# A four-layer transformer block on eight cores: from whole stages to two interleaved token halves

## Chip, cores and metric

The kernel runs on the 8 cores of one Trainium2 chip, one batch element a core, with no exchange between cores. The metric is the device time of the slowest core in microseconds. Engines are named as in the profile: PE (TensorE), ACT (ScalarE), DVE (VectorE), POOL (GpSimd), SP (which issues the DMAs).

## What is computed

Each core has `x` (256 tokens of 256 numbers), a conditioning vector of 256 and a context of 77 tokens of 192. Four layers follow one another. Each is, with its own weights and details:

```
h = norm(x) * (1 + scale) + shift          # scale, shift from cond
x = x + attention(h, h) @ Wo + b            # self: 16 heads
h = norm(x) * (1 + scale) + shift
x = x + attention(h, context) @ Wo + b      # cross: 77 keys
h = norm(x) * (1 + scale) + shift
x = x + gelu(h @ W1 + b1) @ W2 + b2         # layer 1: (h@A + a) * gelu(h@B + b)
```

Heads are 64 wide in layers 0 and 1 ("big"), 16 wide in layers 2 and 3. Layer 0 rotates queries and keys by sine and cosine tables (rope).

## The kernel before

There are 12 stages, layer by layer `self`, `cross`, `ff`. Every product runs in half precision in three matmuls (function `product`, high x high, high x low, low x high, lines L564 to L566): ACT writes the high part of a result as it leaves PSUM, and DVE the low part (the result less the high part). Weights come in chunks of 128x1024 through five staging slots; ACT splits off the high part (L928) and POOL the low part (L1472), or POOL multiplies a modulation chunk by the condition (L1482) and DVE sums it (L1303). Everything that waits for PSUM takes turns in a ring of 7 banks; the eighth holds the output of attention.

A stage covers all 256 tokens. A unit of self-attention is one head with both token tiles (scores 128 x 512), of cross-attention two heads. In step `s` of a stage an engine issues its part for unit `s` and for units some steps back: scores (PE) and row maxima (DVE L1261) and exponentials (ACT L1024) at `s`, transposition of the probabilities (PE L816) 3 steps later, their high and low parts (ACT L1032, DVE L1100) 4, the weighing of values (PE) 5, division by the sums (DVE L1276, L1282) 6, transposition of the heads (PE L852) 7, their split 8, and their share of the output projection 9 steps later:

```
TURN, SPLIT_TURNED, WEIGH, DIVIDE, TURN_HEADS, SPLIT_HEADS, OUT = 3, 4, 5, 6, 7, 8, 9
```

`st.fill` lays projections of the same or the next stage into steps. After the last step all outputs are added to `x` (L1297), then come the norm of both tiles (statistics on DVE L1103, L1112, L1117, a power on POOL L1494, the normalisation on DVE L1122, transposition on PE L666, scale and shift on DVE L1131 and ACT L938, splits L945, L1138), and the opening projections of the next stage. POOL adds the output bias to `x` beforehand (L1501). PE issues filler matmuls of zeros at the stage boundaries (`keep_clock`, L654), their numbers from the table `IDLE`. An ff stage projects eight tiles, two at a time, applies the activation (ACT L1013, twice: once to the high part in SBUF and once back to PSUM), and projects out token tile by token tile. Each engine issues its own instructions in the order of its loops and waits on semaphores.

## Time and profile before

| | |
|---|---|
| median of 3 runs | 493.58 us (488.48 to 498.84) |
| the profiled execution | 483.21 us |
| its span, slowest core | 481.4 us (cores 475.4 to 481.4) |
| mean granted TensorE clock, slowest core | 0.908 |
| DVE busy | 332.4 us (69%), 760 instructions |
| ACT busy | 282.9 us (59%), 658 instructions |
| POOL busy | 183.1 us (38%), 118 instructions |
| PE matmuls | 371.8 us (77%), 3868 instructions |

The span runs from the first to the last instruction of one core in one profiled execution; the time holds what lies around it too. Spans of matmuls overlap each other, so PE's busy time is above what it needs.

### The profile page before, as it was taken

To read this page: it belongs to the slowest core of one execution; us is meant where nothing else is said; L and a number is where in the kernel's file an instruction comes from. 1 tells how busy PE (TensorE), PEld (TensorE's weight loads), DVE (VectorE), ACT (ScalarE), POOL (GpSimd) and SP (SyncE) were. 2 spreads that over 40 slices of the span, in tenths; PEclk is the share of its full clock that TensorE was granted. 3 is DMA by queue.
4 is the path that set the end of the run, shared out by engine and by line. 5 is a ranking of instruction groups with operands and counts; after the bars stand their busy time and mean duration, and the time that the engine had idled before them with its cause. 6 is when DMAs were issued, how large, how long until landed. Compare 5 with 4: busy or idle time off the path is not lost.

```text
span 481.4 us, 10070 instructions; the slowest of 8 cores (475.4 to 481.4 us)
## 1 busy us (share of the span) xinstructions
PE 371.8 (77%) x3868; PEld 287.1 (60%) x3868; DVE 332.4 (69%) x760; ACT 282.9 (59%) x658; POOL 183.1 (38%) x118
## 2 busy tenths in 40 slices
PE   2688799768696599997859797676769777777866
PEld 1445466645585467775749686565456566664645
DVE  3757977857875457777687467899586359985843
ACT  1536678524827389993464547755282847863834
POOL 1737667312904539781530232560130330701010
PEclk9879989989889899999778899799785999897999
DMA  7944455310330507760210305400120213000000
GB/s 164 270 150 131 133 143 164 100 56 1 95 125 7 180 13 219 223 204 15 57 45 1 121 1 168 152 1 1 25 75 1 99 13 132 1 3 0 3 1 23
DMA packets 13479, 39.90 MB, mean 83 GB/s; under 512 B 1483, under 2 KB 4472, under 8 KB 13432
## 3 DMA queue, kind: packets, MB, share of 16 engines
q1 hardware_dynamic: 13432, 39.25, 27.4%
q8 instruction: 32, 0.52, 0.5%
q14 instruction: 15, 0.12, 0.1%
HBM read 38.99 MB, written 0.26 MB: 82 GB/s over the span
## 4 chain that ended last, share of the span: by engine, by line
PE 40%; DVE 32%; ACT 19%; issue 4%; DMA 2%; POOL 2%; SPq 0%; DVEq 0%; ACTq 0%; POOLq 0%
PE bank L564 11%; PE bank L566 10%; PE bank L565 10%; ACT probs L1024 6%; DVE turned L1100 5%; DVE neg_max L1261 5%; PE bank L816 3%; DVE keys L1148 3%; PE bank L731 2%; ACT turned L1032 2%; DVE mod_raw L1303 2%; DMA vec<-in_vectors 2%; ACT tall L1013 2%; ACT ff_w L928 2%; ACT bank L1013 2%
## 5 line engine op out<-in xcount | busy, mean ns | idle before, releaser
L1024 ACT ACTIVATE probs<-bank,neg_max 128x256 f32<-128x256 f32 (+1 forms) x256 | 85.2, 418 | 48.0 <-DVE neg_max L1261 47.3
L1261 DVE TENSOR_REDUCE neg_max<-bank 128x2 f32<-128x512 f32 (+1 forms) x96 | 58.8, 614 | 25.1 <-PE bank L566 24.1
L1100 DVE TENSOR_TENSOR turned<-bank,turned 128x512 f16<-128x512 f32 (+1 forms) x96 | 64.9, 676 | 14.6 <-ACT turned L1032 13.9
L816 PE MATMUL bank<-ident,probs 128*128 128x128 f32 (+1 forms) x384 | 65.0, 299 | 5.4 <-DVE turned L1100 3.4
L1494 POOL TENSOR_TENSOR rstd<-var_eps,minus_half 128x2 f32<-128x2 f32 (+1 forms) x15 | 9.7, 646 | 147.2 <-DVE var_eps L1117 147.2
L1032 ACT CAST turned<-bank 128x512 f16<-128x512 f32 (+1 forms) x96 | 57.1, 607 | 8.1 <-PE bank L816 8.1
L1472 POOL TENSOR_TENSOR self_w<-staging,self_w 128x1024 f16<-128x1024 f32 x18 | 39.0, 2167 | 47.5 <-ACT self_w L928 47.0
L816 PEld LDWEIGHTS bank<-ident,probs 128*128 128x128 f32 (+1 forms) x384 | 47.8, 158 | 13.3 <-issue 10.5
L1472 POOL TENSOR_TENSOR cross_w<-staging,cross_w 128x1024 f16<-128x1024 f32 (+1 forms) x21 | 43.8, 2085 | 29.3 <-ACT cross_w L928 28.6
L1472 POOL TENSOR_TENSOR ff_w<-staging,ff_w 128x1024 f16<-128x1024 f32 x18 | 38.4, 2132 | 32.4 <-ACT ff_w L928 31.9
L938 ACT ACTIVATE hidden<-bank,shift,gain 128x128 f32<-128x128 f32 x24 | 10.9, 455 | 66.0 <-PE bank L666 65.8
L1100 DVE TENSOR_TENSOR tall<-bank,tall 128x256 f16<-128x256 f32 (+2 forms) x55 | 25.4, 473 | 22.2 <-ACT bank L1013 18.2
L564 PE MATMUL bank<-keys,queries 64*128 64x256 f16 (+1 forms) x128 | 36.7, 286 | 5.1 <-issue 4.1
L564 PE MATMUL bank<-values,turned 128*128 128x65 f16 (+1 forms) x256 | 25.0, 184 | 16.4 <-DVE turned L1100 16.1
L566 PE MATMUL bank<-keys,queries 64*128 64x256 f16 (+1 forms) x128 | 36.8, 287 | 0.0
L565 PE MATMUL bank<-keys,queries 64*128 64x256 f16 (+1 forms) x128 | 36.6, 286 | 0.0
L564 PEld LDWEIGHTS bank<-values,turned 128*128 128x128 f16 x256 | 22.0, 98 | 20.7 <-DVE turned L1100 18.9
L564 PE MATMUL bank<-hidden,ff_w 128*128 128x128 f16 (+1 forms) x112 | 25.1, 250 | 5.2 <-DVE hidden L1138 5.2
L564 PE MATMUL bank<-hidden,self_w 128*128 128x128 f16 (+1 forms) x112 | 25.7, 252 | 4.1 <-DVE hidden L1138 4.1
L666 PE MATMUL bank<-ident,hidden 128*128 128x128 f32 x48 | 10.1, 324 | 22.5 <-DVE hidden L1122 13.8
L928 ACT CAST self_w<-staging 128x1024 f16<-128x1024 f32 x20 | 21.3, 1064 | 8.6 <-DMA staging<-in_w 8.5
L564 PE MATMUL bank<-values_c,turned 77*128 77x65 f16 (+1 forms) x128 | 15.8, 195 | 13.0 <-DVE turned L1100 11.4
(196 smaller groups left out, 1248.0 us busy)
## 6 DMA issues: line engine op xcount, KB each, us to landing
staging<-in_w SPq DMA_DIRECT2D x58, 512.0 KB, 4.6
staging<-in_mod_w SPq DMA_DIRECT2D x11, 512.0 KB, 4.3
rows<-in_out_b SPq DMA_DIRECT2D x12, 128.0 KB, 4.5
x<-in_x SPq DMA_DIRECT2D x1, 256.0 KB, 2.9
staging<-in_w SPq DMA_DIRECT2D x1, 256.0 KB, 5.9
out_dram<-x SPq DMA_DIRECT2D x2, 128.0 KB, 1.7
cond<-in_cond SPq DMA_DIRECT2D x1, 128.0 KB, 3.9
cos_t<-in_cos_t SPq DMA_DIRECT2D x1, 128.0 KB, 7.7
```

The lines of the kernel that those rows point to most:

```text
L564: nc.tensor.matmul(o, left[HI], right[HI], start=start, stop=False)
L565: nc.tensor.matmul(o, left[HI], right[LO], start=False, stop=False)
L566: return nc.tensor.matmul(o, left[LO], right[HI], start=False, stop=stop)
L816: last = nc.tensor.transpose(g[0:n, i * N + qt * P:i * N + (qt + 1) * P], probs[:, ring, at:at + n], ident[:])
L928: nc.scalar.copy(chunk_out(c, HI), staged(c)).then_inc(weights_high, 1)
L1013: last = nc.scalar.activation(to[:, cut], bank(st, what)[:, cut], func, bias=col(f"ff_b1_{st.layer}", 2 * i + j))
L1024: last = nc.scalar.activation(probs[:, ring, r * w:(r + 1) * w], bank(st, ("scores", u))[:, r * w:(r + 1) * w], ACT.Exp, bias=neg_max[:, m ...
L1032: nc.scalar.copy(turned[0:n, (st.unit0 + u) % TURNED, HI], bank(st, ("turn", u))[0:n])\
L1100: return nc.vector.tensor_tensor(o, src, high, ALU.subtract)
L1148: nc.vector.tensor_scalar(key_store(st)[:, h, :, 0:st.width], tile, col("mask", h % st.hpt), None, ALU.mult).then_inc(keys_placed, 1)
L1261: nc.vector.tensor_reduce(neg_max[:, (st.unit0 + u) % 4, 0:rows_n], s, AXX, ALU.max, negate=True)\
L1472: nc.gpsimd.tensor_tensor(chunk_out(c, LO), staged(c), chunk_out(c, HI), ALU.subtract)\
```

## The change

All stages run in two halves of 128 tokens, and one table of steps (`STEPS`) holds the order of everything on all engines, across stages. A unit of self-attention is now two heads with one token tile, of cross-attention four heads with one; there are 8 and 4 units for each half. In a layer that begins at step `base`, self half 0 starts at `base`, self half 1 at `base` + 8, cross half 0 at `base` + 17 (+ 18 in layer 0), cross half 1 at `base` + 25 (+ 26), and the next layer at `base` + 42 (+ 43). Norm, projections, activation and output of each half have steps of their own, in the gaps of this table. The lags are 2, 3, 4, 5 and 6 steps; the division of a pair stands in the step of its weighing, and the split of the heads in the step of their transposition. Projections work on 128 tokens and up to four tiles of output. In layers 0 and 1 the scores of two units are issued together, alternating between rows 0 to 63 and 64 to 127. The activation of a plain ff stage is made once, in PSUM, and copied to the high part. The ring has 6 banks, and each token half has an output bank. The filler matmuls are left out but for the first eight. The power and the bias addition run once for each half.

```diff
-RING = 7
-OUT_BANK = 7
+RING = 6
+OUT_BANK = 6
...
-TURN, SPLIT_TURNED, WEIGH, DIVIDE, TURN_HEADS, SPLIT_HEADS, OUT = 3, 4, 5, 6, 7, 8, 9
+TURN, SPLIT_TURNED, WEIGH, TURN_HEADS, OUT = 2, 3, 4, 5, 6
...
+FIRST = 5
+CROSS0, CROSS1 = (18, 17, 17, 17), (26, 25, 25, 25)
+FF_GATED = [("gate", 0), ("gate", 1), ("up", 0), ("up", 1)]
+FF_PLAIN = [("f", 0), ("f", 1)]
+
+BASE = [FIRST]
+for _layer in range(1, LAYERS):
+    BASE.append(BASE[-1] + CROSS1[_layer - 1] + 17)
+N_STEPS = BASE[-1] + CROSS1[-1] + 15
...
+LOADS = [
+    {-2: [("w", 0, 5)], 0: [("w", 0, 6)], 1: [("w", 0, 7)], 2: [("mod", 0, 1)],
+     **{3 + c: [("w", 1, c)] for c in range(8)}, **{11 + c: [("w", 2, c)] for c in range(4)},
+     16: [("mod", 1, 0)], 18: [("mod", 1, 1)], 20: [("mod", 1, 2)], 22: [("w", 3, 0)], 23: [("w", 3, 1)],
+     27: [("w", 3, 2)], 29: [("w", 3, 3)], 31: [("w", 3, 4)], 33: [("w", 3, 5)]},
+    {0: [("w", 3, 6)], 1: [("w", 3, 7)], **{2 + c: [("w", 4, c)] for c in range(8)},
+     **{10 + c: [("w", 5, c)] for c in range(6)}, 16: [("mod", 2, 0)], 18: [("mod", 2, 1)], 20: [("mod", 2, 2)],
+     23: [("w", 6, 0)], 27: [("w", 6, 1)]},
+    {0: [("w", 7, 0)], 2: [("w", 7, 1)], 4: [("w", 7, 2)], **{6 + 2 * c: [("w", 8, c)] for c in range(4)},
+     16: [("mod", 3, 0)], 18: [("mod", 3, 1)], 20: [("mod", 3, 2)], 23: [("w", 9, 0)], 27: [("w", 9, 1)]},
+    {0: [("w", 10, 0)], 2: [("w", 10, 1)], **{4 + 2 * c: [("w", 11, c)] for c in range(4)}},
+]
...
+def plan_steps():
+
+    steps = [Step() for _ in range(N_STEPS)]
+
+    for layer in range(LAYERS):
+        own, cross, ff = STAGES[3 * layer:3 * layer + 3]
+        base, c0, c1 = BASE[layer], BASE[layer] + CROSS0[layer], BASE[layer] + CROSS1[layer]
+        half_starts = ((own, 0, base), (own, 1, base + 8), (cross, 0, c0), (cross, 1, c1))
+        for st, tok, first in half_starts:
+            for u in range(st.units):
+                at = first + u
+                if st.kind == "self" and st.big:
+                    steps[at].scores += [(st, u, tok), (st, u + 1, tok)] if u % 2 == 0 else []
+                else:
+                    steps[at].scores.append((st, u, tok))
+                steps[at].soft.append((st, u, tok))
+                steps[at + TURN].turn.append((st, u, tok))
+                if st.kind == "cross" or u % 2:
+                    j = u if st.kind == "cross" else u // 2
+                    steps[at + WEIGH].weigh.append((st, j, tok))
+                    if st.big or j == 3:
+                        steps[at + TURN_HEADS].turn_heads.append((st, j if st.big else 0, tok))
+                        steps[at + OUT].out.append((st, j if st.big else 0, tok))
+
+        o, p = c0 + 9, c1 + 9
+        names = FF_GATED if layer == 1 else FF_PLAIN
+
+        for new, tok, out_at in ((cross, 0, base + 13), (cross, 1, base + 21), (ff, 0, o), (ff, 1, p)):
+            steps[out_at + 1].collect.append((STAGES[new.index - 1], tok))
+            steps[out_at + 2].norm.append((new, tok))
+        steps[o + 2].last += [(ff, (n, i, 0)) for n, i in names]
+        steps[p + 2].last += [(ff, (n, i, 1)) for n, i in names]
+        steps[o + 5].last.append((ff, ("out", 0)))
+        steps[p + 4].last.append((ff, ("out", 1)))
+        steps[o + 6].collect.append((ff, 0))
+        steps[p + 5].collect.append((ff, 1))
+        if ff.following:
+            new = ff.following
+            steps[o + 7].norm.append((new, 0))
+            steps[p + 6].norm.append((new, 1))
+            if new.big:
+                for at, found in ((o + 8, [("q", 0, 0), ("k", 0, 0)]), (p + 2, [("v", 0, 0)]),
+                                  (p + 4, [("q", 1, 0), ("k", 1, 0), ("v", 1, 0)]),
+                                  (p + 6, [("k", 0, 1), ("v", 0, 1)])):
+                    steps[at].last += [(new, x) for x in found]
...
+            fill(own, s0=[("k", 1, 1)], s2=[("v", 1, 1)], s4=[("q", 0, 1)], s6=[("q", 1, 1)])
+            fill(cross, s9=[("kc", 0)], s10=[("kc", 1)], s12=[("vc", 0)], s14=[("vc", 1)])
...
+def products_at(step):
+
+    made = [(st, ("scores", u, tok)) for st, u, tok in step.scores]
+    made += [(st, ("h", tok, d)) for st, tok in step.norm for d in range(DT)]
+    made += [(st, ("turn", u, tok)) for st, u, tok in step.turn]
+    made += step.fill
+    made += [(st, ("heads", j, tok)) for st, j, tok in step.weigh]
+    made += [(st, ("ot", m, tok)) for st, m, tok in step.turn_heads]
+    made += [(st, ("out", tok)) for st, m, tok in step.out if m == (3 if st.big else 0)]
+    return made + step.last
...
+            def scores_of_two(st, u, tok):
+
+                both = u, u + 1
+                wait_queries_keys(st, u, tok)
+                for v in both:
+                    wait_bank(st, ("scores", v, tok))
+                rows = [slice(0, 64), slice(64, P)]
+                for hh in range(2):
+                    t = u + hh
+                    for n, (a, b) in enumerate(((HI, HI), (HI, LO), (LO, HI))):
+                        for r, v in zip(rows, both):
+                            last = nc.tensor.matmul(bank(st, ("scores", v, tok))[:, hh * N:(hh + 1) * N],
+                                                    queries[r, a, t, tok_cut(tok)], keys[r, t, b],
+                                                    start=n == 0, stop=n == 2)
+                            if hh == 1 and n == 2:
+                                last.then_inc(product_made, 1)
...
+            for step in STEPS:
+                if len(step.scores) == 2:
+                    scores_of_two(*step.scores[0])
+                elif step.scores:
+                    scores(*step.scores[0])
+                for st, tok in step.norm:
+                    turn_hidden(st, tok)
+                for st, u, tok in step.turn:
+                    turn(st, u, tok)
+                for st, what in step.fill:
                     project(st, what)
-                for s in range(st.steps):
-                    if s < st.units:
-                        scores(st, s)
-                    if 0 <= s - TURN < st.units:
-                        turn(st, s - TURN)
-                    for what in st.fill.get(s, []):
-                        project(*owned(STAGES, st, what))
-                    for j in pairs_at(st, s, WEIGH):
-                        weigh_values(st, j)
-                    for t in tiles_at(st, s, TURN_HEADS):
-                        turn_heads(st, t)
-                    for t in tiles_at(st, s, OUT):
-                        project_out(st, range(TT), [t])
-                if st.kind == "ff":
-
-                    for tok in range(TT):
-                        project_out(st, [tok], range(FT))
-                for t in range(st.nt) if st.kind != "ff" else []:
-                    if not any(t in tiles_at(st, s, OUT) for s in range(st.steps)):
-                        project_out(st, range(TT), [t])
-                for following, what in st.gap:
-                    project(following, what)
+                for st, j, tok in step.weigh:
+                    weigh_values(st, j, tok)
+                for st, m, tok in step.turn_heads:
+                    turn_heads(st, m, tok)
+                for st, m, tok in step.out:
+                    project_out(st, range(2 * m, 2 * m + 2), tok)
+                for st, what in step.last:
+                    project(st, what)
...
+            for g, step in enumerate(STEPS):
+                if g in TABLES:
+                    nc.scalar.activation(table_warm[:], minus_half[:, 0:1], TABLES[g])
+                for st, u, tok in step_at(g - 1).turn:
+                    high_turned(st, u, tok)
+                for st, tok in step.norm:
+                    high_hidden(st, tok)
+                before = step_at(g - 1)
+                for st, what in before.fill + before.last:
                     project(st, what)
+                for st, u, tok in step.soft:
+                    exponentials(st, u, tok)
+                for st, m, tok in step.turn_heads:
+                    high_heads(st, m, tok)
+                for c in step.chunks:
+                    if c[0] == "w":
+                        high_weights(c)
...
+            for g, step in enumerate(STEPS):
+                before = step_at(g - 1)
+                for st, tok in step.collect:
+                    add_out(st, tok)
+                    if st.following:
                         wait_taken(dve, st, ("out", tok))
+                        stats(st.following, tok)
+                        mean_var(st.following, tok)
+                        add_eps(st.following, tok)
+                for st, u, tok in step.soft:
+                    maxima(st, u, tok)
+                for st, tok in step.norm:
+                    hidden_of(st, tok)
+                for st, u, tok in before.turn:
+                    low_turned(st, u, tok)
+                for st, tok in step.norm:
+                    low_hidden(st, tok)
+                for st, tok in step.collect:
+                    if st.following:
+                        normalise(st.following, tok)
+                for st, what in before.fill + before.last:
+                    project(st, what)
+                for st, j, tok in step.weigh:
+                    invert_sums(st, j, tok)
+                    divide_heads(st, j, tok)
+                for st, m, tok in step.turn_heads:
+                    low_heads(st, m, tok)
+                for st, h in step.place:
+                    place_keys(st, h)
...
+                    for j in range(4):
+                        cut = slice(j * P, (j + 1) * P)
+                        last = nc.scalar.activation(bank(st, what)[:, cut], bank(st, what)[:, cut], func,
+                                                    bias=col(f"ff_b1_{st.layer}", 4 * i + j))
                     last.then_inc(act_made, 1)
-
-            def exponentials(st, u):
-
-                act.wait_ge(max_made, st.unit0 + u + 1)
-                rows_n = TT * st.heads
+                    act.wait_ge(act_made, PLAIN.index((st.index, what)) + 1)
+                    nc.scalar.copy(activated(i, tok, HI), quarters(bank(st, what)[:])).then_inc(act_high, 1)
```

## Rows read from the trace of the kernel before

**Rows 1.** The page, busy time of each engine: us, share of the span, instructions
```profile
PE 371.8 (77%) x3868; PEld 287.1 (60%) x3868; DVE 332.4 (69%) x760; ACT 282.9 (59%) x658; POOL 183.1 (38%) x118
```

**Rows 2.** Busy time by stretch; the first number is its length, PEclk the granted clock
```profile
32.60:84.10 51.50, 45.13 (x365) 28.87 (x364) 39.95 (x72) 35.74 (x68) 34.28 (x18) 0.89 0.44 132
84.10:116.10 32.00, 24.95 (x276) 19.19 (x275) 22.78 (x55) 11.44 (x27) 8.16 (x6) 0.95 0.20 61
...
128.50:173.90 45.40, 34.47 (x331) 27.35 (x332) 25.63 (x69) 24.60 (x55) 17.08 (x11) 0.89 0.32 101
173.90:211.60 37.70, 37.70 (x381) 27.75 (x380) 27.27 (x51) 36.10 (x69) 29.82 (x14) 1.00 0.62 182
211.60:236.40 24.80, 18.55 (x243) 15.50 (x241) 16.69 (x42) 11.33 (x28) 13.53 (x8) 0.86 0.25 76
252.20:296.50 44.30, 38.86 (x405) 33.69 (x404) 26.53 (x73) 22.25 (x49) 9.78 (x8) 0.92 0.14 41
296.50:329.70 33.20, 23.68 (x281) 19.96 (x278) 31.13 (x55) 21.90 (x48) 15.59 (x7) 0.90 0.31 106
329.70:349.20 19.50, 13.29 (x157) 9.31 (x156) 12.81 (x43) 6.93 (x19) 1.97 (x2) 0.82 0.12 20
360.40:398.50 38.10, 29.92 (x310) 23.48 (x309) 19.64 (x60) 20.38 (x47) 8.60 (x7) 0.85 0.17 42
398.50:425.60 27.10, 22.01 (x269) 18.78 (x266) 25.26 (x51) 21.77 (x46) 8.52 (x4) 0.94 0.13 52
425.60:444.00 18.40, 13.12 (x157) 9.33 (x156) 11.42 (x39) 7.24 (x19) 1.97 (x2) 0.81 0.00 1
444.00:452.90 8.90, 6.69 (x98) 5.68 (x96) 7.96 (x27) 8.13 (x33) 0.00 (x0) 1.00 0.01 2
452.90:481.40 28.50, 19.39 (x222) 14.79 (x220) 13.51 (x41) 13.10 (x34) 1.97 (x2) 0.99 0.03 11
```

**Rows 3.** Timeline of layer 3, self to cross: start us, us, operation, idle before
```profile
424.93 0.69 DVE L1261 TENSOR_REDUCE neg_max<-bank 128x2 f32<-128x512 f32 x1 [0.46 <-PE bank L566]
...
435.38 0.76 DVE L1297 TENSOR_TENSOR x<-bank,x 128x256 f32<-128x256 f32 x2 [1.43 <-PE bank L566]
...
437.44 0.71 POOL L1494 TENSOR_TENSOR rstd<-var_eps,minus_half 128x2 f32<-128x2 f32 x1 [18.77 <-DVE var_eps L1117]
...
443.96 0.48 DVE L1261 TENSOR_REDUCE neg_max<-bank 128x4 f32<-128x308 f32 x1 [0.68 <-PE bank L566]
```

**Rows 4.** Groups by line and shape: count, busy us and mean ns, idle before
```profile
L1261 DVE TENSOR_REDUCE neg_max<-bank 128x2 f32<-128x512 f32 x64 | 43.8, 685 | 20.3 <-PE bank L566 19.9
...
L1100 DVE TENSOR_TENSOR turned<-bank,turned 128x512 f16<-128x512 f32 x64 | 43.4, 678 | 9.0 <-ACT turned L1032 8.8
...
L1472 POOL TENSOR_TENSOR ff_w<-staging,ff_w 128x1024 f16<-128x1024 f32 x18 | 38.4, 2132 | 32.4 <-ACT ff_w L928 31.9 <-POOL ff_w L1472 0.5
...
L1013 ACT ACTIVATE tall<-bank,vec 128x256 f16<-128x256 f32 x24 | 10.5, 514 | 1.1 <-PE bank L566 1.1
```

**Rows 5.** Timeline of DVE, layer 1 cross norm, two like operations
```profile
228.10 0.44 DVE L1138 TENSOR_TENSOR hidden<-hidden 128x256 f16<-128x256 f32 x1 [0.35 <-ACT hidden L945]
228.95 2.08 DVE L1138 TENSOR_TENSOR hidden<-hidden 128x256 f16<-128x256 f32 x1 [0.41 <-ACT hidden L945]
```

**Rows 6.** The filler matmuls, grouped
```profile
L654 PE MATMUL bank<-zeros 128*128 128x512 f16 x62 | 20.0, 470 | 0.0
```

**Rows 7.** Timeline of PE, layer 3, granted clock at the low level
```profile
434.22 0.42 PE L566 MATMUL bank<-self_w,tall 128*128 128x256 f16 x1
434.43 0.42 PE L564 MATMUL bank<-self_w,tall 128*128 128x256 f16 x1
```

**Rows 8.** Timeline of PE, scores of layer 0, clock at the high level
```profile
68.19 0.27 PE L566 MATMUL bank<-keys,queries 64*128 64x256 f16 x1
68.30 0.27 PE L564 MATMUL bank<-keys,queries 64*128 64x256 f16 x1
```

1298 lines of the change are left out of this document (562 added, 736 removed).

## The prediction

> **What bounds the kernel now.** No engine bounds it as a whole. The page's first part gives the matmul row 371.8 us of 481.4, but matmul spans overlap there, and DVE, whose spans don't, 332.4 us, 69% [rows 1]. If DVE were the limit the kernel would take about 340 us, so at least 140 us are waiting. To see where, I took the start of every row maximum (`neg_max`, one for each attention unit) from DVE's timeline and cut the span there. Between the first and the last maximum of a stage, attention runs; from the last maximum of a stage to the first of the next it drains, projects out, normalises and projects again [rows 2]. The reader should see two regimes. In the four self-attention stretches one engine is nearly full: layer 0 DVE 40.0 and the matmul row 45.1 of 51.5 us, layer 1 ACT 36.1 of 37.7, layer 2 DVE 31.1 of 33.2, layer 3 DVE 25.3 of 27.1. In the stretches between them it isn't: from self to cross 32.0, 24.8, 19.5 and 18.4 us, 94.7 together, DVE busy 63.7; from cross to the next layer 45.4, 44.3 and 38.1, and 28.5 to the end, 156.3 together, DVE busy 85.3. So 251 us, over half of the span, go by with DVE 59% busy. The four cross stretches, what lies between these rows, take 48.3 us (12.4, 15.8, 11.2, 8.9), and 32.6 us pass ahead of the first maximum.
>
> Layer 3 shows what such a gap is made of [rows 3]: last maximum 424.93, the output added to x at 435.38 after PE had made DVE wait 1.43 us, the power on POOL at 437.44, the first cross maximum at 443.96. That is 19.0 us of one chain in which each engine works once and hands on, 10.5 us of it draining the pipeline (the output follows its scores by up to 9 steps), 8.6 us norm and projection, and nothing of another stage lies beside it.
>
> **The change part by part.** The profiled execution took 483.21 us, 1.8 more than its span; the sum is made on it. The three timed runs have a median of 493.58, 2.1% above it, so I scale the result by 1.021.
>
> *Cross half 0 under the self drain.* The table starts the four units of cross half 0 at step 17 or 18 while self half 1, whose last unit is at 15, drains up to step 22. Half of the 48.3 us of the cross stretches [rows 2] stops being time of its own: 24 us off.
>
> *Self to cross.* The gap is now one half's chain. Operations on both halves shrink: the add is 0.76 us for two, so about 0.4 for one, and the normalisations likewise [rows 3]; the drain has 6 steps of lag in place of 9. By itself that chain is about 13 us in layer 3. But DVE has to do the other half's work in it: 3 units of drain and 4 cross units are seven low parts at 0.68 us, 4 maxima at 0.48 [rows 3, 4], six divisions with reciprocals at 0.4, a norm of some 2.4, key placing and low parts of queries some 3: 14.9 us. With 85% of it busy, 17.5 us; layer 2 has three modulation sums more (19.5), layer 1 wide projections (20.5), layer 0 the rotations (23.5). Together 81 for 94.7: 14 us off.
>
> *Cross to the next layer.* Layer 2 as the pattern. Drain and norm of half 1, 11.5 us (the 19.0 of [rows 3] less projection, scores and the shrinkage above); wait behind half 0's projection, which stands ahead of half 1's turns in PE's order, 4; the two activation sets of one half, 5.1 (four of 128 columns and a copy each; 0.51 us for one of 256 columns [rows 4] bounds four narrow ones at 2.1 from above and 1.0 from below); low part 0.7; the second half of the out projection 1.5; add 0.45; norm chain 3.9; keys, placing and scores 3.5. That is 31 for 38.1. Layer 1's gated form 36 for 44.3, layer 0 32 for 45.4 (its POOL and DVE work on the modulations moves away from the norm), and the tail, without next projections, 25 for 28.5. Together 124 for 156.3: 32 us off. What is late next here is this same chain of half 1; half 0 only hides work, it cannot shorten it.
>
> *What is absorbed.* Half 0's drain, norm (2.4 us of DVE) and first query tiles now run in the full self stretches. In layer 1 ACT is full, but four fills of projections are left there where nine were, which gives the time back in part (+2); layer 2 loses its modulation sums to the cross stage (0); layer 3 +2; layer 0, where rotations go by halves, +3; and the head has three rotations ahead of the first score where it had two, +2. Sum +9.
>
> *Matmuls.* Projections go from 256 moving columns to 128, with twice the weight loads. Columns are the same, and the opening tiles of before already run that way; I take 0. Element counts of ACT and DVE splits stay. The plain FF activation is made once and copied instead of made twice: four narrow ones and a copy for four of 256 columns, +1 us a layer on ACT, within the 5.1 above. 15 powers and 12 bias additions on POOL become 24 each; a power can queue behind a weight chunk of 2.13 us [rows 4] just when a norm waits, and DVE's half-precision operation beside POOL can take 2.08 us in place of 0.44 [rows 5]. I put that into the next term.
>
> *One order for two streams.* Each engine issues the table in order, so a stall of a norm (PE waits in `turn_hidden` and again for `hidden`) holds the other half's turns, scores and maxima behind it. PE waits some 1 to 2 us at each of 24 half norms; where DVE and ACT have queued work it costs nothing, where not all of it. 0 to 24 us; I take 6, as each wait has about 1.4 us of maxima and low parts beside it.
>
> *Shorter lags and a ring of six.* `invert_sums` now waits for `weigh_values` of its own step, and in steps with two fills the bank for `heads` is released only by that step's exponentials. A maximum, its exponentials and 48 weighings in a row are then some 4 us per two units where 4.9 are available, so only crowded steps of layers 0 and 1 suffer: 0 to 12 us, I take 5, since after the first eight steps few have fills.
>
> *Clock.* 62 filler matmuls go [rows 6]. They are 13 us of issue inside waits, so nothing is gained; they may have kept the clock. At the low level (1.2 GHz) six 256-column matmuls step by 0.21 us, at the high one (2.4 GHz) by 0.11 [rows 7, 8]. The self-to-cross gap of layer 1, with no filler, is at 0.86, and layer 3's, with five, at 0.81 [rows 2]: fillers made little difference there, and after the change PE has fewer long waits but no full stretches in the gaps. From -4 to +25; I take +4.
>
> *Sum.* -24 - 14 - 32 + 9 + 6 + 5 + 4 = -46: 483.2 - 46 = 437, DVE then 76% busy. Scaled by 1.021: 446 us.
>
> *Two row groups at once.* `scores_of_two` alternates matmuls on rows 0 to 63 and 64 to 127 into two banks. Before, one such matmul of 256 columns begins every 0.11 us [rows 8], 192 of them a layer in layers 0 and 1, 21 us each. I count no gain in the sum: layer 1 is held by ACT. If pairs ran together 21 us of PE's time would go, and of it what layer 0 waits for PE in its first steps, about 5 us. The Trainium skill (TensorEngine Tiling, Key Properties) says that different row tiles can execute in parallel, and that a change of tiling mode drains the engine; the first would give that rival, the second speaks for pairing too, since there are half as many changes. No row of before shows two groups in turn.
>
> **The rivals.** (1) *The halves hold each other.* If the table's order makes most of the overlap nominal, half of the 70 us of the first three terms is lost: 483.2 - 35 + 24 = 472, or 482 scaled. For it: POOL, PE and DVE all wait in a norm, and three of four gaps have only DVE's 11 to 17 us to lay beside. Against: the parts come from different stages and wait for different engines. (2) *The overlap is clean*: the small terms stay near their lower ends, 483.2 - 70 + 9 = 422, 431 scaled. (3) *Row groups in parallel*, 5 below the forecast: 432, 441 scaled. (4) *Slower: the clock.* The gaps and cross stretches are to last about 229 us after the change (81 + 24 + 124), with PE issuing in bits. If it stays at the low level in nearly all of them, some 110 us of issue time there double; PE then is the engine that both streams share, and more than half of it shows: +70, 507, 518 scaled. It decides against the change once more than about two thirds of these stretches (now a third or less) are at the low level. For it: gaps end at 0.5 already, fillers are gone. Against: waits of 5 us and more are what the change breaks up. (5) *It doesn't do what it says*: weights come too late for the earlier projections and steps wait for chunks. Chunks keep their rate of one a step in layers 0 and 1 and POOL its 2.1 us each; this would show as 480 to 490.
>
> **How the numbers follow.** Forecast 0.52, clean 0.12, row groups 0.06, held 0.14, chunks 0.04, clock 0.12. Forecast, clean and row groups all lie more than 2% below 493.6 (below 483.7), and of the held and chunk cases about half: faster 0.79, same 0.09, slower 0.12. Two per cent is about what a measurement of this kernel can tell from no change. Range: the forecast's terms give 431 to 470 scaled; to leave out no more than 2 in 10 it reaches down to 422 and up over the held case to 488.
>
> **What would show it.** After: DVE at 74 to 78% of the span, distance from last self maximum to first maximum of cross half 1 17 to 24 us with four narrow maxima inside it, the tail 25 us, self stretches within 3 us of now, granted clock 0.85 to 0.92. The forecast is wrong if self stretches grow by more than 3 us each (lags, ring), if maxima of cross half 0 come bunched behind `hidden` waits, or if the clock falls below 0.8.

## The result, and the profile after

The changed kernel takes 580.9 us (median of 4, 577.4 to 582.9) against 494.2 for the kernel before (4 runs, 488.5 to 498.8): ratio 1.196, 95% interval 1.188 to 1.204. Some executions of each kernel are a few per cent slower, with a lower granted clock on some of the cores; the ratios here and below leave them out, which puts the kernel before at about 486 us here. It is a fifth slower where I forecast 10% faster, and outside my range.

The page after, span and busy time of each engine, is the counterpart of [rows 1]. DVE is busy 12 us more and ACT 8; the span is 97 us longer, so most of the 97 us are waiting.

```profile
span 578.5 us, 10436 instructions; the slowest of 8 cores (570.3 to 578.5 us)
PE 389.6 (67%) x4006; PEld 300.4 (52%) x4006; DVE 344.3 (60%) x784; ACT 290.6 (50%) x681; POOL 188.3 (33%) x139
```

Busy time by stretch after, cut at row maxima as in [rows 2]: in turn self, self to cross half 1, cross half 1 (layers 0 and 1 only here), cross to next.

```profile
34.20:112.40 78.20, 48.42 (x446) 33.20 (x446) 44.33 (x89) 37.77 (x72) 34.45 (x20) 0.83 0.35 97
112.40:158.30 45.90, 32.55 (x340) 26.25 (x341) 31.79 (x64) 17.91 (x45) 19.27 (x12) 0.81 0.23 72
158.30:167.70 9.40, 3.65 (x39) 3.12 (x37) 4.25 (x11) 5.08 (x16) 4.07 (x4) 1.00 0.06 11
167.70:221.60 53.90, 38.13 (x398) 30.64 (x397) 27.87 (x55) 23.92 (x54) 10.65 (x10) 0.81 0.13 41
221.60:264.70 43.10, 32.08 (x429) 25.50 (x426) 29.05 (x59) 37.67 (x72) 30.57 (x16) 0.96 0.63 169
264.70:300.30 35.60, 27.61 (x326) 24.26 (x327) 22.65 (x51) 16.31 (x43) 15.13 (x9) 0.76 0.26 72
300.30:306.30 6.00, 3.61 (x39) 3.08 (x38) 4.22 (x11) 3.40 (x15) 0.55 (x1) 1.00 0.00 0
306.30:364.30 58.00, 41.18 (x404) 34.50 (x403) 25.87 (x75) 21.42 (x55) 6.66 (x8) 0.75 0.10 29
364.30:400.10 35.80, 25.83 (x285) 16.71 (x283) 31.30 (x68) 26.17 (x57) 18.25 (x11) 0.93 0.40 104
400.10:427.40 27.30, 15.34 (x171) 12.40 (x172) 21.33 (x57) 11.60 (x33) 7.51 (x5) 0.69 0.14 39
...
434.10:481.30 47.20, 29.92 (x284) 24.85 (x283) 19.94 (x55) 20.08 (x52) 6.66 (x8) 0.75 0.17 40
481.30:515.40 34.10, 27.32 (x273) 17.48 (x271) 29.10 (x67) 25.58 (x55) 14.10 (x8) 0.89 0.06 17
515.40:538.10 22.70, 14.59 (x171) 11.85 (x172) 15.70 (x52) 11.16 (x34) 1.27 (x2) 0.75 0.01 1
...
545.10:578.50 33.40, 20.23 (x216) 17.26 (x214) 11.26 (x30) 13.25 (x36) 1.79 (x3) 0.78 0.03 9
```

Added up (layer 2's and 3's cross half 1 are 6.7 and 7.0 us):

| stretch | before | my sum | after |
|---|---|---|---|
| head | 32.6 | 34.6 | 34.2 |
| four self | 149.5 | 161.5 | 191.2 |
| self to last cross maximum | 143.0 | 105 | 160.6 |
| cross to next, and tail | 156.3 | 124 | 192.5 |

"My sum" puts 2 of the absorbed work on the head, 7 of it and the 5 for lags on self; 10 more for order and clock had no place. Nothing became shorter. The self stretches are 42 us longer with little more work in them: layer 0's DVE is busy 44.3 us now and was 40.0, but its stretch went from 51.5 to 78.2.

The boundary of layer 2 (layers count from 0) shows the mechanism. I call it a hold: one half's instruction waits, and everything of the other half behind it in the same engine's order waits too. "Drain" is what follows the last scores of a half up to its output in x. DVE's timeline after (start us, us, operation, idle before it and what ended it): the last cross maximum of half 1, and how its drain goes on.

```profile
433.59 0.48 DVE L1253 TENSOR_REDUCE neg_max<-bank 128x4 f32<-128x308 f32 x1
...
436.24 1.13 DVE L1129 TENSOR_TENSOR hidden<-hidden 128x256 f16<-128x256 f32 x1 [0.16 <-ACT hidden L940]
...
446.40 0.23 DVE L1271 TENSOR_TENSOR heads<-bank,recips 128x64 f32<-128x64 f32 x1
...
448.59 0.42 DVE L1113 TENSOR_TENSOR x<-bank,x 128x256 f32<-128x256 f32 x1 [1.97 <-PE bank L590]
...
450.55 0.41 DVE L1106 TENSOR_SCALAR hidden<-x,mv,rstd 128x256 f32<-128x256 f32 x1 [0.66 <-POOL rstd L1441]
...
450.87 0.17 DVE L1265 RECIPROCAL recips<-bank 128x4 f32<-128x4 f32 x1
...
454.98 0.42 DVE L1113 TENSOR_TENSOR x<-bank,x 128x256 f32<-128x256 f32 x1 [1.69 <-PE bank L590]
```

PE's timeline over the same time (the first matmul of some of its blocks), and behind it the last two exponentials of half 1 on ACT:

```profile
437.42 0.23 PE L588 MATMUL bank<-hidden,ff_w 128*128 128x128 f16 x1 [2.54 <-DVE hidden L1129]
...
441.74 0.61 PE L830 MATMUL bank<-ident,probs 128*77 128x128 f32 x4
...
445.70 0.27 PE L588 MATMUL bank<-ff_w,tall 128*128 128x256 f16 x1
...
448.32 0.17 PE L588 MATMUL bank<-values_c,turned 77*128 77x17 f16 x1
...
451.36 0.65 PE L875 MATMUL bank<-ident,heads 128*128 128x128 f32 x2
...
453.44 0.37 PE L588 MATMUL bank<-cross_w,tall 128*128 128x256 f16 x1 [1.43 <-DVE tall L1089]
```

```profile
432.98 0.97 ACT L1027 ACTIVATE probs<-bank,neg_max 128x77 f32<-128x77 f32 x4 [2.02 <-DVE neg_max L1253]
...
436.11 0.96 ACT L1027 ACTIVATE probs<-bank,neg_max 128x77 f32<-128x77 f32 x4
```

Read them together. Half 1's row maxima are done by 434.1, its third unit's probabilities by 434.0 and its fourth's by 437.1. PE stands 2.54 us for half 0's `hidden`, makes half 0's feed-forward projections, and only at 441.74 turns the third unit's probabilities, 7.8 us after they were ready. Half 0's output projection at 445.70 stands ahead of half 1's last weighing at 448.32, and on DVE the whole norm of half 0 (448.59 to 450.96) ahead of the division at 450.87. Half 1's x is added at 454.98, 21.4 us after its last maximum; before, the x of both halves came 10.5 us after it (359.95 to 370.44). Half 0 gained nothing by going first: the next layer's first scores need both.

### The profile page after: what moved, and what is told of

It reads as the page before. It is cut to its first block, busy times and chain, and to the rows that moved or that the text cites. A ratio compares the mean times of both kernels' runs of the same rounds, so it can differ in the third digit from the quotient of the medians.

```text
span 578.5 us, 10436 instructions; the slowest of 8 cores (570.3 to 578.5 us)
## 1 busy us (share of the span) xinstructions
PE 389.6 (67%) x4006; PEld 300.4 (52%) x4006; DVE 344.3 (60%) x784; ACT 290.6 (50%) x681; POOL 188.3 (33%) x139
## 4 chain that ended last, share of the span: by engine, by line
PE 36%; DVE 32%; ACT 19%; issue 6%; DMA 3%; POOL 3%; SPq 1%; DVEq 0%; ACTq 0%; POOLq 0%
PE bank L588 10%; PE bank L590 9%; PE bank L589 9%; ACT probs L1027 5%; DVE neg_max L1253 4%; DVE turned L1089 4%; PE bank L764 2%; DVE mod_raw L1290 2%; ACT ff_w L925 2%; ACT turned L1035 2%; DVE tall L1089 2%; PE bank L816 2%; DVE hidden L1106 2%; DVE hidden L1129 2%; PE bank L830 2%
## 5 line engine op out<-in xcount | busy, mean ns | idle before, releaser
L830 PE MATMUL bank<-ident,probs 128*128 128x128 f32 (+1 forms) x384 | 68.1, 307 | 14.5 <-ACT probs L1027 9.6
L1441 POOL TENSOR_TENSOR rstd<-var_eps,minus_half 128x1 f32<-128x1 f32 x24 | 13.1, 548 | 196.7 <-DVE var_eps L1101 196.4
L1253 DVE TENSOR_REDUCE neg_max<-bank 128x2 f32<-128x512 f32 (+1 forms) x96 | 58.7, 613 | 26.8 <-PE bank L816 14.9
L830 PEld LDWEIGHTS bank<-ident,probs 128*128 128x128 f32 (+1 forms) x384 | 51.5, 163 | 27.5 <-issue 20.5
L1089 DVE TENSOR_TENSOR tall<-bank,tall 128x256 f16<-128x256 f32 (+1 forms) x50 | 25.3, 506 | 46.1 <-ACT tall L1019 24.0
L588 PE MATMUL bank<-hidden,ff_w 128*128 128x128 f16 x160 | 39.7, 270 | 15.6 <-DVE hidden L1129 15.6
L675 PE MATMUL bank<-ident,hidden 128*128 128x128 f32 x48 | 12.0, 335 | 43.5 <-DVE hidden L1106 32.7
L588 PE MATMUL bank<-hidden,self_w 128*128 128x128 f16 x160 | 36.0, 254 | 7.6 <-DVE hidden L1129 7.6
L589 PE MATMUL bank<-hidden,ff_w 128*128 128x128 f16 x160 | 39.7, 270 | 0.0
L590 PE MATMUL bank<-hidden,ff_w 128*128 128x128 f16 x160 | 39.6, 269 | 0.0
L589 PE MATMUL bank<-hidden,self_w 128*128 128x128 f16 x160 | 35.9, 254 | 0.0
L590 PE MATMUL bank<-hidden,self_w 128*128 128x128 f16 x160 | 35.8, 253 | 0.0
L1047 ACT CAST tall<-bank 128x256 f16<-128x256 f32 x34 | 12.7, 375 | 39.5 <-PE bank L875 39.5
L675 PEld LDWEIGHTS bank<-ident,hidden 128*128 128x128 f32 x48 | 5.9, 157 | 49.3 <-DVE hidden L1106 37.9
L764 PE MATMUL bank<-by_sin,rot_m 128*128 128x512 f32 (+1 forms) x28 | 16.9, 694 | 20.2 <-DVE by_sin L1161 20.1
```

Of the source, the lines that this page charges most:

```text
L588: nc.tensor.matmul(o, left[HI], right[HI], start=start, stop=False)
L589: nc.tensor.matmul(o, left[HI], right[LO], start=False, stop=False)
L590: return nc.tensor.matmul(o, left[LO], right[HI], start=False, stop=stop)
L675: nc.tensor.transpose(bank(st, ("h", tok, d))[:, 0:P], xn[:, tok, d], ident[:])\
L764: nc.tensor.matmul(g, rot_m[:], by_sin[:, rotation(st, group) % 2, 0:many * n], start=True, stop=True)\
L830: last = nc.tensor.transpose(g[0:n, i * P:(i + 1) * P], probs[:, ring, i * n:(i + 1) * n], ident[:])
```

## The experiments

The versions were timed in groups, each group on a chip of its own; the times are the slowest core's. Between groups a difference of a few microseconds is uncertain.

**Half 0's feed-forward moved behind half 1's drain.**

```
- steps[o + 2].last += [(ff, (n, i, 0)) ...]      steps[o + 5].last.append((ff, ("out", 0)))
+ steps[p + 1].last += [(ff, (n, i, 0)) ...]      steps[p + 3].last.append((ff, ("out", 0)))
- collect o + 6, norm o + 7, next q and k o + 8
+ collect p + 4, norm p + 5, next q, k and v p + 5
```

> The changed kernel, but half 0 of each ff stage is projected only once half 1 of the cross stage has drained (one step ahead of half 1's own ff projection), its output and the next norm following as late as they can. Theory H (a half's norm and wide projection stand in PE's order ahead of the other half's drain and hold it): each of the four stretches from cross to the next layer loses 4 to 8 us, 20 to 30 us off the 578. Theory O (overlap of the ff halves does work for us and the loss is elsewhere): slower by 5 us or more, since half 0's ff no longer lies under half 1's drain.

554.5 us (553.4 to 555.3), 26 less than the changed kernel. DVE's timeline of this kernel in layer 2, last cross maximum and half 1's x:

```profile
417.57 0.48 DVE L1253 TENSOR_REDUCE neg_max<-bank 128x4 f32<-128x308 f32 x1
...
429.99 0.42 DVE L1113 TENSOR_TENSOR x<-bank,x 128x256 f32<-128x256 f32 x1 [1.69 <-PE bank L590]
```

12.4 us where it was 21.4. The four stretches from cross on are 48.2, 46.5, 41.9 and 28.3 us, together 28 less; the self stretches are within 2 us of the changed kernel's, each. That is one hold shown, with its price.

**Longer lags.** A product and its use lie one step or more further apart, with the lags of the kernel before.

```
- TURN, SPLIT_TURNED, WEIGH, TURN_HEADS, OUT = 2, 3, 4, 5, 6
+ TURN, SPLIT_TURNED, WEIGH, TURN_HEADS, OUT = 3, 4, 5, 7, 9     (division one step after weighing; table 3 steps longer)
```

> The changed kernel with the lags of the kernel before (3, 4, 5, division one step behind the weighing, heads 7, their split 8, output 9) and its table moved apart by three steps where that asks for it. Theory L1: 40 us or more off, layer 0's self stretch back from 78 to about 60 us. Theory L2 (norms and projections of one half hold the other's units): under 20 us off, the gaps from cross to the next layer stay above 45 us. Theory C: no change.

571.5 us (570.1 to 589.5), ratio 1.166 (1.153 to 1.179). In the changed kernel PE and DVE wait for each other in turn within layer 0's self steps, here PE's rotation and after it a division on DVE:

```profile
58.61 2.08 PE L764 MATMUL bank<-by_sin,rot_m 128*128 128x512 f32 x2 [6.17 <-DVE by_sin L1161]
...
62.05 0.18 DVE L1265 RECIPROCAL recips<-bank 128x4 f32<-128x4 f32 x1 [3.49 <-PE bank L590]
```

During PE's wait DVE's order had a modulation sum and the context's statistics (51.90 to 56.08) ahead of the next row maximum and of `by_sin`:

```profile
51.90 1.21 DVE L1290 TENSOR_REDUCE mod_raw<-staging 128x4 f32<-128x1024 f32 x1
...
56.08 0.68 DVE L1253 TENSOR_REDUCE neg_max<-bank 128x2 f32<-128x512 f32 x1
```

With the longer lags the self stretches, the first two of them here, fall to 64.7, 36.7, 31.4 and 31.2 us, together 27 less:

```profile
32.90:97.60 64.70, 44.27 (x428) 31.15 (x429) 40.87 (x79) 37.28 (x70) 34.59 (x19) 0.79 0.37 115
209.40:246.10 36.70, 29.01 (x398) 23.43 (x395) 25.78 (x48) 35.35 (x68) 29.44 (x14) 0.95 0.64 183
```

But the drain is three steps longer, and each of these steps still holds half 0's work: the stretches from cross on grew to 57, 61.5, 51 and 37 us. Most of the gain was given back there: 9 us are left of it.

**Both.** 

> The two repairs together: the lags of the kernel before and half 0's ff after the drain of cross half 1. Apart they gave 26 and 10 us. If both causes are apart from each other: 36 us or a little more, as a_lags gained 14 and 6 us in the self stretches of layers 0 and 1 and lost in the drains, whose hold the other repair takes away: 578 - 40 = 538 us by span. If they are the same wait told twice: 550.

545.9 us, ratio 1.115 (1.102 to 1.128). Together they take 35 off 580.9, the sum of 26 and 9: the two gains add. The lags still lengthen the drains, though half 0's feed-forward no longer stands in them: the four stretches from cross on are 14 us longer than with the first repair alone.

**The lags alone, in the kernel before.**

```
- TURN, ..., OUT = 3, 4, 5, 6, 7, 8, 9
+ TURN, ..., OUT = 2, 3, 4, 4, 5, 5, 6
```

> The kernel before with the lags of the change (2, 3, 4, division in the step of the weighing 4, heads 5 and 5, output 6), nothing else. Theory L1, that short lags alone put the engines in lockstep: slower by 25 us or more, self stretches longer by 4 us each. Theory L2, that short lags only hurt where the table lays norms and projections of another half between them: within 10 us of the kernel before, perhaps faster by up to 10, since drains have three steps less.

499.5 and 499.9 us in two runs, against 489.5 for the kernel before on that chip: about 10 us or 2%, no interval. The self stretches of this kernel are about 10 us longer in all, where short lags cost the changed kernel's 27. In the whole time the cost is alike, 10 and 9 us, since in the changed kernel the shorter drains give most of it back.

**The fillers.** Out of the kernel before (all `IDLE` counts 0):

> The kernel before without its 54 boundary fillers (the eight at the start stay). Theory C, the clock: the change lost its time by the fillers and the low clock; then the kernel before should lose a good part of the 97 us too, at least 25, and its mean clock should fall to about 0.83. Theory L, lockstep: the time went to engines that wait for each other inside a step; then this run is slower by under 2% (up to 10 us), the clock near 0.88.

495.6 us against 489.5, ratio 1.015 (1.010 to 1.021). Into the changed kernel, 8 or 5 ahead of each norm turn:

```
  def turn_hidden(st, tok):
+     if st.index:
+         keep_clock(st, ("h", tok, 0), 8 if st.kind == "ff" else 5)
```

> The changed kernel with filler matmuls again, 8 ahead of each transposition of an ff norm and 5 ahead of each other norm's, in both halves. Theory C: mean clock back to 0.9 and 30 us or more off the 578. Theory L: the clock rises some, the time moves by under 12 us either way.

569.5 us, ratio 1.162 (1.153 to 1.172), at a granted clock of 0.87 to 0.89 where it was 0.82 to 0.84: 11 us by the slowest core, 7 between the medians of the eight cores in the profiled executions. Into the kernel with both repairs:

> The same with filler matmuls ahead of the norms' transpositions. They gave 2% in the changed kernel, most of it in the stretches from cross to the next layer, where PE ran wide projections at the low clock. If the clock is its own term: 8 to 11 us under a_ffl_lags. If the fillers only covered the hold: within 4 us of it.

544.3 us, ratio 1.113 (1.102 to 1.125), 2 us. With both repairs the granted clock had stayed at 0.80 to 0.84, and the fillers brought it to 0.89 to 0.90. So the repairs didn't raise the clock, and little hung on it there; why it is lower after the change isn't shown.

**Cross half 0 out of the self drain,** four steps later, directly ahead of half 1. First in the changed kernel:

```
- CROSS0, CROSS1 = (18, 17, 17, 17), (26, 25, 25, 25)
+ CROSS0, CROSS1 = (22, 21, 21, 21), (26, 25, 25, 25)
```

> The changed kernel with the cross units of half 0 moved by four steps to right ahead of those of half 1, so that no cross unit lies in the drain of self half 1 and both halves' ff stages come together; projections of values for the next layer two steps later. Theory H: the drains run free, 20 us or more off. Theory O: the cross units lose their cover, slower by 4 x 4 us or so. If both hold in part, within 10 us.

573.7 us (572.5 to 574.6), 7 less. Then on top of both repairs:

> The changed kernel with half 0's feed-forward behind half 1's drain and with the longer lags (545.9 us), and now cross half 0 moved four steps, so that its scores stand directly ahead of half 1's. Theory (what stands between the halves in the order costs more than it hides): moving the cross half out of the drain took 7 us off the changed kernel, so 536 to 541 us, all of it from the stretches between the last self maximum and the last cross maximum (55.0, 43.6, 37.5, 31.4 us in the 545.9 us kernel). Rival (with the other repairs made the overlap of cross half 0 pays as intended): its 8, 6, 3.5 and 4 us come back on the path, 555 to 565 us.

537.4 us, ratio 1.100 (1.091 to 1.110), 8.5 less. The overlap that I put down at -24 costs 7 to 8.5 us by the slowest core, 2.5 and 6 between the medians of the eight cores in the profiled executions. In both pairs of traces the stretches from the last self to the last cross maximum get about 15 us shorter, and those behind them 6 to 9 us longer. A cross half's maxima span 4 to 9 us, and its softmax, turns and weighings stand between the drain operations of self half 1 on each engine.

**Half 0's cross norm and query projection out of it too:**

```
- steps[out_at + 2].norm.append((new, tok))
+ steps[base + 25 if new is cross and not tok else out_at + 2].norm.append((new, tok))
- CROSS0, CROSS1 = (25, 24, 24, 24), (29, 28, 28, 28)
+ CROSS0, CROSS1 = (28, 27, 27, 27), (32, 31, 31, 31)     (queries at 25 to 30)
```

> As the kernel before this one, and the cross norm of half 0, its turn and its query projection are moved behind half 1's output projection as well, so that between self and cross nothing of half 0 stands ahead of half 1's drain; the four cross score steps of each half follow. Theory (the halves' interleaved order holds both): the stretches from the last self maximum to the last cross maximum come within 4 us of the kernel before the change (44.6, 40.7, 30.9, 27.5 us), and the time is 520 to 535 us. Rival (each half's norm, turn and projection is a serial chain with its own latencies, and two of them in a row cost more than one over 256 tokens): no faster than the kernel with only cross half 0 moved, 540 to 560 us.

548.4 us, ratio 1.120 (1.107 to 1.132), 11 us slower than with cross half 0 alone moved, on the same chip (6 between the medians of the cores). The rival holds here: this part of the overlap pays. So not all of the overlap is at fault; some of what it hides is worth hiding. The trace of this kernel also shows what else lengthens layer 2's drain, DVE beside modulation chunks on POOL (372.94 to 379.93), where two key placings take 0.42 us together just before (369.78); POOL's chunks stand last:

```profile
373.00 2.43 DVE L1107 TENSOR_SCALAR hidden<-x,mv,rstd 128x256 f32<-128x256 f32 x1
...
375.70 4.29 DVE L1140 TENSOR_SCALAR keys_c<-key_tile,vec 128x154 f16<-128x154 f16 x2
...
372.94 6.99 POOL L1430 TENSOR_TENSOR staging<-staging,cond 128x1024 f32<-128x1024 f32 x3
```

**The modulation sums eight steps earlier,** on top of both repairs.

> The 545.9 us kernel with the loads of the modulation chunks, and with them their weighted sums on VectorE (three of 1.21 us and the gains behind them), eight steps earlier: they fall in the second half of the self steps and no longer in the drain. Theory (those sums stand ahead of the evictions and of hidden_of in VectorE's order during the drain): 3 layers by some 3 us, 535 to 541 us. Rival (they lie in waits of VectorE, and in the self steps VectorE is the busier engine): 544 to 550 us.

548.5 us, ratio 1.124 (1.114 to 1.133): no gain. Layer 2's stretch from the last self to the last cross maximum fell from 37.5 to 29.7 us, but its self stretch rose from 31.0 to 36.6, and layer 1's from 35.8 to 42.0. What the drain gained, the self stretches lost.

**Layer 0's rotations spread,** one rotation a step.

> The 545.9 us kernel with layer 0's rotations spread: one rotation a step in place of two, and two steps between a raw product and its rotation for the second half's queries. Theory (layer 0's self steps wait for rotations whose inputs are made one step earlier, TensorE standing up to 6.2 us for by_sin with scores and weighings queued behind): layer 0's self stretch falls from 63.6 us by 5 to 10, time 536 to 541 us. Rival (the stretch is held by the in-order softmax chain and VectorE's work, whatever the rotations' place): within 2 us of 545.9.

539.4 us, ratio 1.104 (1.093 to 1.115); layer 0's self stretch 63.6 to 59.2 us.

**Row groups.** The pairs taken apart in the changed kernel, and put into the kernel before:

```
- for hh ...: for n, (a, b) ...: for r, v in zip(rows, both): matmul
+ for r, v in zip(rows, both): for hh ...: for n, (a, b) ...: matmul
```

> The changed kernel with the scores of two units on rows 0 to 63 and 64 to 127 issued one after the other instead of in turn, same banks and same point of release. If pairs run side by side in the array, an alternating block of twelve took about 0.8 us and now takes 1.4 to 1.5 us, 16 blocks in layers 0 and 1: up to 10 us slower, less where PE waits anyway (I expect 3 to 6). If they don't, no difference.

> The kernel before with the one part of the change that saves an engine work: in layers 0 and 1 the scores of two heads issued together, alternating between the row halves, once in two steps. If pairs run side by side PE saves 0.6 us for two heads, 10 us in all; layer 1 is held by ACT and stays, layer 0 may give 2 to 5 us: 0 to 5 us faster. If banks of the ring of seven then come too late: slower by up to 5 us.

583.6 us (582.8 to 593.2) and 488.6 us (485.4 to 493.1), no ratio for either: in the whole time, too little to call. The matmuls themselves did change. PE in layer 1's self stretch, the 12 score matmuls of a pair, alternated in the changed kernel and taken apart:

```profile
234.78 0.83 PE L816 MATMUL bank<-keys,queries 64*128 64x256 f16 x12 [0.34 <-ACT probs L1027]
```

```profile
235.47 1.05 PE L816 MATMUL bank<-keys,queries 64*128 64x256 f16 x12 [1.67 <-ACT probs L1027]
```

Twelve take 0.83 us from first start to last end when they alternate and 1.05 when the groups follow one another; at the step of [rows 8] their starts alone would span 1.2. In the kernel before the pairs shortened two stretches: from the first to the last self maximum layer 0 took 46 us where it took 48 to 51, and layer 1 35.5 where it took 37.1, on each of the eight cores. Other stretches of that execution were longer, at a granted clock of 0.84 to 0.87 where it was 0.89 to 0.92.

**Together.** Both repairs, cross half 0 moved, rotations spread and the fillers:

> All that helped so far put together: the changed kernel with longer lags, half 0's feed-forward behind half 1's drain, cross half 0 directly ahead of half 1, layer 0's rotations spread, and the filler transpositions (8 and 5) before each norm turn. Without the fillers the single gains add up to 545.9 - 8.5 - 6.5 = 531 us. Theory (the low clock in the norm chains is a small term once the holds are gone: the fillers gave 1.6 us on the 545.9 us kernel): 526 to 531 us. Rival (the drains are now bound by TensorE at half clock, granted 0.71 in the stretch from cross to layer 3's self against 0.85 in the kernel before): 512 to 522 us.

537.1 us, ratio 1.101 (1.094 to 1.107). The spread rotations and the fillers add nothing to 537.4, as far as two chips compare: neither theory's number came. Then, without the fillers, half 1's norm turn ahead of half 0's next projections:

```
- for at, found in ((p + 5, [("k", 0, 0), ("q", 0, 0), ("v", 0, 0)]),
+ for at, found in ((p + 6, [("k", 0, 0), ("q", 0, 0), ("v", 0, 0)]),     (layer 1 likewise)
```

> The same without the fillers, and with the order at the end of a layer changed: the norm turn of half 1 stands ahead of half 0's query, key and value projections instead of behind them. Theory (half 1's hidden waited 4.0 us on TensorE, which had half 0's projections in front of the turn, and the first self scores need the keys of both halves): 531 less three boundaries of some 3 us, 519 to 525 us. Rival (half 0's projections only move into a wait of the same length): 529 to 533 us.

530.5 us, ratio 1.088 (1.082 to 1.094). With the fillers as well:

> Both of the last two together, fillers and the turns first. Theory: the two gains add, 515 to 523 us, still 5 to 7% over the kernel before, which leaves the rest to what two half-size chains in a row cost. Rival (some order exists in which the halves pay): under 495 us.

526.1 us, ratio 1.080 (1.073 to 1.087), the best order of halves that I found; the turns took 11 off 537.1. The granted clock is 0.89 to 0.91, that of the kernel before (0.89 to 0.92), and it is still 8% slower. Its stretches of layers 1 and 2 and its tail, to hold beside [rows 2] (in turn self, self to last cross maximum, cross to next):

```profile
201.70:238.20 36.50, 28.87 (x396) 22.80 (x394) 25.67 (x48) 35.24 (x68) 29.38 (x14) 0.95 0.64 184
238.20:275.00 36.80, 28.88 (x367) 24.37 (x363) 25.49 (x57) 20.61 (x57) 16.52 (x11) 0.91 0.27 85
275.00:325.90 50.90, 42.31 (x480) 34.85 (x477) 30.41 (x89) 22.02 (x60) 7.17 (x9) 0.93 0.11 33
325.90:357.60 31.70, 23.57 (x254) 15.25 (x251) 26.98 (x58) 24.77 (x54) 13.92 (x7) 0.95 0.38 118
357.60:391.20 33.60, 19.89 (x208) 14.39 (x208) 27.84 (x63) 15.93 (x49) 11.75 (x8) 0.80 0.12 36
391.20:433.70 42.50, 32.57 (x342) 24.25 (x339) 22.69 (x68) 20.19 (x54) 7.18 (x9) 0.86 0.15 45
...
493.10:527.20 34.10, 24.78 (x265) 19.04 (x262) 14.84 (x44) 13.77 (x38) 2.54 (x4) 0.85 0.03 9
```

Of the 46 us between the two profiled spans (the medians are 38 apart), 24 lie in the four stretches from cross on, 17 in layer 0 from its first self to its last cross maximum, 4 in the head. Layers 1 and 2 have their self stretches back. What the 24 are shows in DVE's timeline of layer 2. Before, the last cross maximum, the two halves' x and the end of their norm:

```profile
359.95 0.46 DVE L1261 TENSOR_REDUCE neg_max<-bank 128x4 f32<-128x308 f32 x1
...
370.44 0.76 DVE L1297 TENSOR_TENSOR x<-bank,x 128x256 f32<-128x256 f32 x2 [1.48 <-PE bank L566]
...
376.07 0.43 DVE L1138 TENSOR_TENSOR hidden<-hidden 128x256 f16<-128x256 f32 x1 [0.41 <-ACT hidden L945]
```

The same in this best version:

```profile
390.68 0.47 DVE L1256 TENSOR_REDUCE neg_max<-bank 128x4 f32<-128x308 f32 x1
...
400.80 0.42 DVE L1116 TENSOR_TENSOR x<-bank,x 128x256 f32<-128x256 f32 x1 [1.35 <-PE bank L591]
...
405.94 0.42 DVE L1092 TENSOR_TENSOR tall<-bank,tall 128x256 f16<-128x256 f32 x1
...
407.43 0.42 DVE L1116 TENSOR_TENSOR x<-bank,x 128x256 f32<-128x256 f32 x1 [1.07 <-PE bank L591]
...
412.97 0.42 DVE L1132 TENSOR_TENSOR hidden<-hidden 128x256 f16<-128x256 f32 x1 [0.68 <-ACT hidden L943]
```

Before, both halves go through one chain of 6.1 us (370.44 to 376.50), as pairs of instructions on each engine. Now half 0's x comes 10.1 us after the last maximum (390.68; before 10.5 for both), and in the other layers 1 us later than both did before. Half 1's comes 6.5 to 6.8 us behind it, in each of the four layers: 26 us. The last try moved half 0's feed-forward norm directly ahead of half 1's, and its projections behind both:

> As the best version so far (526.1 us), but the feed-forward norm of half 0 is normalised and turned directly ahead of half 1's instead of behind half 0's own output, with its projection behind both turns: the order of the kernel before at this one boundary, in half-size instructions. There half 1's x came 6.5 to 6.8 us behind half 0's in all four layers, since its last head turn (404.32) stands behind half 0's norm turn (403.89). Theory (the norm of one half in the order ahead of the other's drain is what still costs): half 1's x comes 2 to 3 us behind half 0's, each boundary is 3 to 4 us shorter, 511 to 516 us. Rival (two half-size chains cost as much in any order, as the self-to-cross move showed with 11 us lost): 525 to 531 us.

533.2 us, ratio 1.089 (1.083 to 1.095), 7 us slower. Both theories missed, the rival's time (525 to 531) too. Mine: half 1's x came 6.0 us behind half 0's in layer 2, hardly sooner. PE's timeline shows the wait that is left:

```profile
405.71 0.69 PE L878 MATMUL bank<-ident,heads 128*128 128x128 f32 x2 [2.89 <-DVE heads L1274]
```

The head turn no longer stood behind a norm turn, but it waited 2.89 us for the division, which stands on DVE behind half 0's x and statistics. It stood there in the best version too; with one hold gone, the next one set the time. Half 0's projections, which had run ahead of half 1's norm turn, now came behind both turns. So the 6 us are partly order still; how much of them the halved chain costs in the best order is open.

## Why the prediction was wrong

**The step that failed is "One order for two streams"**, the wait of one half in an order that both share, which I took at +6 from 0 to 24. I saw that a stall of a norm holds the other half's turns and scores, but priced it by the length of a wait (1 to 2 us) and offset it with queued work. What is held is more: behind the wait stands the whole block that it feeds. One such place, half 0's feed-forward with its projections ahead of half 1's drain, was worth 26 us by itself. I had met it in "wait behind half 0's projection" at 4 us for layer 2; from last maximum to x it was 9.

**It took the first three terms with it.** "Cross half 0 under the self drain", -24: the runs without it are 7 and 8.5 us faster, so nothing of the 24 was there and the sign was wrong. "Self to cross", -14, and "cross to the next layer", -32, treated half 1 as a chain of its own with half the work. The measured stretches are 160.6 and 192.5 us where I had 105 and 124. Even in the best order found that chain ends 6.5 us behind half 0's, and half 0's is no earlier than both were before, but for 0.4 us in layer 2. This chain of waits didn't halve with its tokens. Each add fell from 0.76 us for two to 0.42 for one, but from x to the end of the norm one half takes 5.2 and 6.0 us (400.80 to 406.03, 407.43 to 413.39) where both took 6.1 together; the hand-overs between PE, ACT, DVE and POOL stayed, and are now paid twice. How much of that is the hand-overs and how much is order isn't separated. What did pay is half 0's cross norm and projection under the drain, 11 us.

**"Shorter lags and a ring of six"**, +5 from 0 to 12: net, the lags cost 9 us, alone and beside the first repair alike, and 10 in the kernel before, within my bounds. The parts were larger than I had thought: 27 us of the self stretches came back with the longer lags, and the longer drains took most of it again. So the number held, and the account behind it, that only crowded steps of layers 0 and 1 suffer, didn't: layers 2 and 3 gave 7 of the 27. The ring of six banks wasn't tried alone.

**Clock**, +4 from -4 to +25: the fillers gave the changed kernel 11, within the range. Rival (4) came nearest in time (518), but isn't the cause: with the fillers, at a granted clock of 0.87 to 0.89, the changed kernel still takes 569.5 us, and at the clock of before the best version is still 8% slower. **Absorbed** (+9): not separated from the rest. In the best version layer 3's self stretch kept 4 us and layer 0's 6, layers 1 and 2 are 1 us shorter each, and the head kept 4, so about 11 where I had 9. (The list of DVE's work under "Self to cross" adds up to 14.5 us, not 14.9; nothing hangs on it.) **Matmuls**, 0: held. The best version's PE row is 386.3 us, 39.7 of it 142 fillers; before it was 371.8, 20.0 of it 62 fillers. Without them that is 347 against 352.

**Row groups** overlap: twelve score matmuls take 0.83 us alternated and 1.05 taken apart. The Trainium skill (TensorEngine Tiling, Key Properties) says that different tiles can work in parallel, and the trace agrees. I counted no gain, and no gain in the whole time can be told from none; but in the kernel before, layer 1's self stretch did get 1.6 us shorter with the pairs, which I had ruled out because ACT holds it.

**The rivals.** The mechanism of (1), the halves hold each other, is what happened, at 0.14 and priced at 482. I bounded it by half of the hoped-for gain; nothing bounded it there, since a hold can cost more than no overlap. Of my three bad signs one showed: self stretches grew by 26.7, 5.4, 2.6 and 7.0 us, three of them by more than 3. The maxima of cross half 0 don't stand in bunches (1 to 5 us apart), and the clock stayed above 0.8. The good signs failed: DVE is busy 60% of the span and not 74 to 78, the last self maximum is 23 to 46 us ahead of cross half 1 and not 17 to 24 (in layer 3 alone it is), the tail takes 33 us and not 25, and the clock is 0.82.

**Open.** Layer 0 keeps 17 us over the kernel before; spread rotations gave 4 us of its self stretch, the rest isn't assigned. The order of the last 6.5 us between the halves is open too. Whether cross half 0's query projections hold the drain of self half 1 wasn't measured: a table with them one step later, on top of both repairs, deadlocks. And a good order may exist that none of these versions found.

## What to carry to other kernels

Two streams in one static order overlap only where each engine's next instruction is ready: before interleaving, walk every wait of one stream and add up the whole block that stands between it and the other stream's next instruction, not the wait alone. Cutting a chain of waits in two can pay its hand-overs twice, and an overlap is worth trying piece by piece: here one piece gave 11 us and another took 7 to 8.5. Slack between producer and consumer helps where the steps are full (27 us) and lengthens every drain; what is left of it (9 us) has to be measured over both.

## What I had not expected of the hardware

Score matmuls on two row groups in turn, 12 of 256 columns, took 0.83 us, 0.07 each with the last one's end, where one group steps by 0.11 [rows 8]; the same twelve with one group after the other took 1.05. DVE operations beside modulation chunks on POOL stretched from 0.21 to 2.15 us each (the two key placings of 0.42 and of 4.29 us), and an f32 normalisation from 0.41 to 2.43; I knew it from one row [rows 5] and gave it no price of its own. Fillers were worth 1.5% to the kernel before, more than the clocks of [rows 2] had made me think.
